# Two attentions of a decoder layer: one shared set of loops becomes two sets

**Trace summary.** The page is one execution under the profiler, slowest core; times in us unless marked ns, Lnnn a source line. Parts: engine busy times, 40 slices in busy tenths (PEclk is TensorE's granted clock), DMA queues, the critical chain, the costliest instruction groups (busy, mean ns, idle before and its releaser), DMA issues. The chain is left out here.

```text
span 1805.2 us, 25992 instructions
## 1 busy us (share of the span) xinstructions
PE 1543.5 (86%) x8898; PEld 1163.3 (64%) x8898; DVE 1039.5 (58%) x2284; ACT 642.7 (36%) x1528; POOL 437.4 (24%) x575
## 2 busy tenths in 40 slices
PE   6899989999995699738986787972999999999995
PEld 4677767777764487625654465651777777777773
DVE  2354544555564365526674767756766666666657
ACT  3344444444442211114553455544322222222212
POOL 1353443444443154315553000100000000000004
PEclk9999999999985799856676798986999999999997
DMA  4101101100000756232222520103221212222207
GB/s 163 36 1 60 60 3 60 60 26 35 25 25 29 248 169 184 91 100 52 60 71 82 198 47 24 24 24 118 92 70 65 67 63 67 67 69 69 70 13 187
DMA packets 74333, 134.06 MB, mean 74 GB/s; under 512 B 8662, under 2 KB 47592, under 8 KB 73448
## 3 DMA queue, kind: packets, MB, share of 16 engines
q1 hardware_dynamic: 72488, 124.16, 21.0%
q0 software_dynamic: 1728, 8.39, 2.4%
HBM read 94.78 MB, written 33.55 MB: 71 GB/s over the span
## 5 line engine op out<-in xcount | busy, mean ns | idle before, releaser
L1767 PE MATMUL ffn_GU<-x2h,ffn_hi 128*128 128x512 f32 x704 | 277.7, 394 | 3.4 <-issue 3.4
L1767 PE MATMUL ffn_GU<-x2l,ffn_hi 128*128 128x512 f32 x704 | 275.1, 391 | 0.0
L314 POOL TENSOR_TENSOR sa_probs<-sa_probs,sa_inverse 128x128 f32<-128x128 f32 (+3 forms) x256 | 179.2, 723 | 280.6 <-DVE sa_inverse L284 280.6
L249 ACT ACTIVATE sa_probs<-sa_S,sa_shift 128x128 f32<-128x128 f32 (+3 forms) x256 | 132.9, 524 | 197.9 <-DVE sa_shift L277 192.6
L236 DVE COPY sa_probs_t<-sa_T 128x128 f32<-128x128 f32 (+2 forms) x192 | 88.4, 487 | 182.2 <-PE sa_T L196 182.1
L475 PE MATMUL sa_projected<-xh,wh 128*128 128x512 f32 x384 | 162.4, 423 | 35.4 <-DVE xl L583 12.2
L1783 PE MATMUL Y<-ffn_hi,ffn_hh 128*128 128x512 f32 x352 | 144.3, 410 | 11.5 <-DVE ffn_raw L1997 3.9
L1876 ACT ACTIVATE ffn_gate<-ffn_GU,ffn_scales 128x512 f32<-128x512 f32 x44 | 30.4, 690 | 345.9 <-PE ffn_GU L1767 345.9
L1767 PEld LDWEIGHTS ffn_GU<-x2h,ffn_hi 128*128 128x128 f32 x704 | 132.7, 188 | 31.7 <-issue 3.6
L475 PE MATMUL sa_projected<-xh,wl 128*128 128x512 f32 x384 | 152.9, 398 | 0.0
L475 PE MATMUL sa_projected<-xl,wh 128*128 128x512 f32 x384 | 152.6, 397 | 0.0
(11 more groups left out here) (240 smaller groups left out, 3039.8 us busy)
## 6 DMA issues: line engine op xcount, KB each, us to landing
ffn_raw<-in_ffn SPq DMA_DIRECT2D x66, 512.0 KB, 3.7
wraw<-in_wqkv SPq DMA_DIRECT2D x24, 512.5 KB, 4.8
scratch_o_hi<-oh SPq DMA_DIRECT2D x8, 512.0 KB, 2.6
scratch_o_lo<-ol SPq DMA_DIRECT2D x8, 512.0 KB, 3.0
woraw<-in_wo SPq DMA_DIRECT2D x8, 512.0 KB, 4.9
oh_t<-scratch_o_hi SPq DMA_DIRECT2D x8, 512.0 KB, 4.7
ol_t<-scratch_o_lo SPq DMA_DIRECT2D x8, 512.0 KB, 6.0
x_t<-in_x SPq DMA_DIRECT2D x8, 512.0 KB, 6.4
```

The source lines that it names most:

```text
L249: act.activation(A.probs[:, s % RING, j, 0:n], A.S[:, j, 0:n], ACT.Exp, bias=A.shift[:, s % RING, j:j + 1], scale=-1.0, accum_out=A.sums[: ...
L314: last = pool.tensor_tensor(p, p, A.inverse[:, u % RING, j:j + 1].broadcast_to((P, n)), ALU.mult)
L1767: last = pe.matmul(bank, w[s][m][:, c * P:(c + 1) * P], x[:, c, at], start=(n == 0), stop=(n == len(terms) - 1))
```

**Starting point.**

| | before |
| --- | --- |
| median of 3 runs | 1804.22 us (1803.9 to 1808.05) |
| profiled execution | 1806.94 us |
| its span in the trace | 1805.2 us |
| TensorE (PE) busy | 1543.5 us, 86% |
| VectorE (DVE) busy | 1039.5 us, 58% |
| ScalarE (ACT) busy | 642.7 us, 36% |
| GpSimd (POOL) busy | 437.4 us, 24% |
| mean granted TensorE clock | 0.893 of full speed |

**Task.**

```python
# first attention: 32 heads of 32, 1024 tokens in 2 sequences of 512 (_L0_attn_ref)
q = (x @ Wq.T + bq).reshape(b, l, h, hd).transpose(0, 2, 1, 3)
k = (x @ Wk.T + bk).reshape(b, l, h, hd).transpose(0, 2, 1, 3)
v = (x @ Wv.T + bv).reshape(b, l, h, hd).transpose(0, 2, 1, 3)
scores = jnp.einsum('bhqd,bhkd->bhqk', q, k) / math.sqrt(hd)
causal = jnp.tril(jnp.ones((l, l), bool))
scores = jnp.where(causal, scores, -jnp.inf)
att = jax.nn.softmax(scores, axis=-1)
out = jnp.einsum('bhqk,bhkd->bhqd', att, v)
...
# second attention: 16 heads of 16 (_L0_xattn_ref), q, k, v from a reading of the residual, q and k turned by rope
scores = jnp.einsum('bqhd,bkhd->bhqk', q, k) / np.sqrt(HD).astype(np.float32)
scores = jnp.where(mask, scores, jnp.float32(-1e+30))
p = jax.nn.softmax(scores, axis=-1)
o = jnp.einsum('bhqk,bkhd->bqhd', p, v)
...
# the layer: attention, the second attention with its read and write, and a gated feed-forward
x = _layernorm(x + _L0_attn_ref(...), axis=-1)
x = _layernorm(x + _L0_xattn_ref(...), axis=-1)
x = _layernorm(x + _L0_ffn_ref(...), axis=-1)
```

**Patch.** The shared loops are replaced by `fused_*` for the first attention and `cross_*` for the second.

First attention: TensorE makes the scores of four heads in one block per unit, with one signal for the four; VectorE takes four minima in a row; the pieces of projection are 13 (the third product of a group is cut in three) and so fill 15 of 16 steps; VectorE's share of the projections comes right after the minima, and before the lifting.

Second attention: the probabilities are turned without normalisation. GpSimd makes the inverse sums (a power of -1) and spreads each over 32 columns, TensorE turns this tile, ScalarE copies it out of PSUM, and VectorE multiplies the output of the value products with it. ScalarE's copy of the output and VectorE's reciprocals go. The scores stay in pairs.

```diff
-def attention_buffers(sb, ps, sem, tag, split_out, out_banks):
+def attention_buffers(sb, ps, sem, tag):
 
...
     A.S = ps(f"{tag}_S", [P, H4, SEQ], F32)
...
+def fused_buffers(sb, ps, sem, tag):
+
+    A = attention_buffers(sb, ps, sem, tag)
+    A.O = ps(f"{tag}_O", [P, SEQ], F32)
+    A.probs_ready = sem(f"{tag}_probs_ready")
     A.out_hi = sem(f"{tag}_out_hi")
     A.out_lo = sem(f"{tag}_out_lo")
-    A.waits_met = sem(f"{tag}_dve_waits_met")
+    return A
+
+
+def cross_buffers(sb, ps, sem, tag):
+
+    A = attention_buffers(sb, ps, sem, tag)
+    A.spread = sb(f"{tag}_spread", [P, RING, H4, 32], F32)
+    A.inverse_t = sb(f"{tag}_inverse_t", [P, RING, P], F32)
+    A.ON = [ps(f"{tag}_ON{r}", [P, 2, P], F32) for r in range(2)]
+    A.spread_ready = sem(f"{tag}_spread_ready")
+    A.inverse_turned = sem(f"{tag}_inverse_turned")
+    A.inverse_lifted = sem(f"{tag}_inverse_lifted")
+    A.normed = sem(f"{tag}_normed")
     return A
 
...
+def score_products(pe, A, Q, g, u, heads):
+
+    b, qb = u // QB, u % QB
+    n, q0 = (qb + 1) * P, b * SEQ + qb * P
+    for term, (q, k) in enumerate(Q.terms):
+        for j in heads:
+            if term == 0:
+
+                since(pe, A.exp_done, g, H4 * UNITS, H4 * (u - 1) + j + 1)
+            at = 32 * j
+            last = pe.matmul(A.S[:, j, 0:n], q[at:at + 32, q0:q0 + P],
+                             k[at:at + 32, b * SEQ:b * SEQ + n], start=(term == 0),
+                             stop=(term == len(Q.terms) - 1), skip_group_check=True)
+    last.then_inc(A.scores_ready, 1)
+
+def turn_pair(pe, A, C, g, u, pair):
+
+    for j in (2 * pair, 2 * pair + 1):
+
+        if j >= 2:
+            since(pe, A.lifted_v, g, LIFTS_V, 3 * u + j - 1)
+        elif j == 0:
+            since(pe, A.lifted_v, g, LIFTS_V, 3 * u)
+        else:
+            since(pe, A.lifted_s, g, LIFTS_S, u)
+        for kc in range(u % QB + 1):
+            last = pe.transpose(A.T[:, j % 2, kc, :], A.probs[:, u % RING, j, kc * P:(kc + 1) * P], C.ident[:, :])
+        last.then_inc(A.turned, 1)
+
...
+def fused_tensor(pe, A, Q, before, C, g, ended=False, beside=nothing, inputs_ready=nothing, values_ready=nothing):
+
+    for s in range(PV_LAG if ended else UNITS):
+        late = None if ended and s >= T_LAG else behind(g, s, T_LAG)
+        if not ended:
+            inputs_ready(g, s)
+            score_products(pe, A, Q, g, s, range(H4))
+        for pair in range(2):
+            beside(2 * s + pair)
+            if late:
+                gt, u = late
+                pe.wait_ge(A.probs_ready, gt * 2 * UNITS + 2 * u + pair + 1)
+                turn_pair(pe, A, C, gt, u, pair)
+            if pair == 0 and (at := behind(g, s, PV_LAG)):
+                values_ready(*at)
+                go, u = at
+                since(pe, A.out_hi, go, UNITS, u)
+                since(pe, A.out_lo, go, UNITS, u)
+                value_products(pe, A, A.O[:, 0:P], go, u, Q.v if s >= PV_LAG else before.v)
+
...
+def fused_vector(dve, A, C, g, r, scale, out_hi, out_lo, out_free, ended=False, beside=nothing):
+
+    def inverses(s, pair):
+        heads = slice(2 * pair, 2 * pair + 2)
+        dve.wait_ge(A.exp_done, g * H4 * UNITS + H4 * s + 2 * pair + 2)
+        dve.reciprocal(A.inverse[:, s % RING, heads], A.sums[:, s % RING, heads]).then_inc(A.inverse_ready, 1)
+
+    for s in range(PV_LAG if ended else UNITS):
+        late = None if ended and s >= T_LAG else behind(g, s, T_LAG)
+        if not ended:
+            dve.wait_ge(A.scores_ready, g * UNITS + s + 1)
+            extrema(dve, A, C, s, range(H4), scale)
+        beside(2 * s)
+        if late:
+            for j in (0, 1):
+                lift(dve.tensor_copy, A, *late, j, dve)
+        if not ended:
+            inverses(s, 0)
+        if at := behind(g, s, PV_LAG):
+            (go, u), ro = at, r if s >= PV_LAG else 1 - r
+            dve.wait_ge(A.out_hi, go * UNITS + u + 1)
+            if u == 0:
+                out_free(go, ro)
+            where = slice(u * P, (u + 1) * P)
+            dve.tensor_tensor(out_lo[ro][:, where], A.O[:, 0:P], out_hi[ro][:, where].bitcast(F32),
+                              ALU.subtract).then_inc(A.out_lo, 1)
+        if not ended:
+            inverses(s, 1)
+        if late:
+            lift(dve.tensor_copy, A, *late, 2, dve)
+        beside(2 * s + 1)
+
+
+def fused_norm(pool, A, g, u):
+
+    n = (u % QB + 1) * P
+    for pair in range(2):
+        pool.wait_ge(A.inverse_ready, g * 2 * UNITS + 2 * u + pair + 1)
+        for j in PAIRS[pair]:
+            p = A.probs[:, u % RING, j, 0:n]
+            last = pool.tensor_tensor(p, p, A.inverse[:, u % RING, j:j + 1].broadcast_to((P, n)), ALU.mult)
+        last.then_inc(A.probs_ready, 1)
+
+
+def cross_tensor(pe, A, Q, before, C, g, ended=False):
 
     for s in range(PV_LAG if ended else UNITS):
         late = None if ended and s >= T_LAG else behind(g, s, T_LAG)
         for pair in range(2):
             if not ended:
-                scores(s, pair)
-            beside(2 * s + pair)
+                score_products(pe, A, Q, g, s, PAIRS[pair])
+            at = behind(g, s, PV_LAG) if pair == 0 else None
+            if at:
+                go, u = at
+                since(pe, A.normed, go, UNITS, u - RING + 1)
+                pe.wait_ge(A.spread_ready, go * UNITS + u + 1)
+                pe.transpose(A.ON[u % RING][:, 1, :], A.spread[:, u % RING].rearrange("p h n -> p (h n)"),
+                             C.ident[:, :]).then_inc(A.inverse_turned, 1)
             if late:
-                turn(*late, pair)
-            if pair == 0 and (at := behind(g, s, PV_LAG)):
-                values(*at, Q.v if s >= PV_LAG else before.v)
...
+def cross_scalar(act, A, g, ended=False):
 
     for s in range(PV_LAG if ended else UNITS):
+        if at := behind(g, s, PV_LAG):
+            go, u = at
+            since(act, A.normed, go, UNITS, u - RING + 1)
+            act.wait_ge(A.inverse_turned, go * UNITS + u + 1)
+            act.copy(A.inverse_t[:, u % RING, :], A.ON[u % RING][:, 1, :]).then_inc(A.inverse_lifted, 1)
         if not ended:
-            exps(s, 0)
-        beside(2 * s)
-        if not ended:
-            exps(s, 1)
-        if at := behind(g, s, PV_LAG):
-            (go, u), ro = at, r if s >= PV_LAG else 1 - r
-            act.wait_ge(A.pv_done, go * UNITS + u + 1)
-            if u == 0:
-                out_free(go, ro)
-            act.copy(out_hi[ro][:, u * P:(u + 1) * P], A.O[u % len(A.O)][:, 0:P]).then_inc(A.out_hi, 1)
-        beside(2 * s + 1)
+            since(act, A.inverse_ready, g, UNITS, s - RING + 1)
+            for pair in range(2):
+
+                since(act, A.turned, g, H4 * UNITS, H4 * (s - RING) + 2 * pair + 2)
+                exponentials(act, A, g, s, PAIRS[pair])
         if not (ended and s >= T_LAG) and (at := behind(g, s, T_LAG)):
             lift(act.copy, A, *at, H4 - 1, act)
...
+def cross_vector(dve, A, C, g, r, out, out_free, ended=False):
 
     for s in range(PV_LAG if ended else UNITS):
         late = None if ended and s >= T_LAG else behind(g, s, T_LAG)
         for pair in range(2):
             if not ended:
-                extrema(s, pair)
+                dve.wait_ge(A.scores_ready, g * 2 * UNITS + 2 * s + pair + 1)
+                extrema(dve, A, C, s, PAIRS[pair], 1.0)
             if late:
                 for j in ((0, 1), (2,))[pair]:
                     lift(dve.tensor_copy, A, *late, j, dve)
-            if pair == 1 and A.split_out and (at := behind(g, s, PV_LAG)):
-                (go, u), ro = at, r if s >= PV_LAG else 1 - r
-                dve.wait_ge(A.out_hi, go * UNITS + u + 1)
-                if u == 0:
-                    out_free(go, ro)
-                where = slice(u * P, (u + 1) * P)
-                dve.tensor_tensor(out_lo[ro][:, where], A.O[u % len(A.O)][:, 0:P], out_hi[ro][:, where].bitcast(F32),
-                                  ALU.subtract).then_inc(A.out_lo, 1)
-            if not ended:
-                inverses(s, pair)
-            beside(2 * s + pair)
-
-
-def attention_norm(pool, A, g, u):
-
-    n = (u % QB + 1) * P
-    for j in range(H4):
-        if j % 2 == 0:
-            pool.wait_ge(A.inverse_ready, g * 2 * UNITS + 2 * u + j // 2 + 1)
-        p = A.probs[:, u % RING, j, 0:n]
-        last = pool.tensor_tensor(p, p, A.inverse[:, u % RING, j:j + 1].broadcast_to((P, n)), ALU.mult)
...
+def cross_spread(pool, A, C, g, u):
+
+
+    pool.wait_ge(A.exp_done, g * H4 * UNITS + H4 * u + H4)
+    pool.tensor_tensor(A.inverse[:, u % RING, :], A.sums[:, u % RING, :], C.minus_one[:, :],
+                       ALU.pow).then_inc(A.inverse_ready, 1)
+    since(pool, A.inverse_turned, g, UNITS, u - RING + 1)
+    pool.wait_ge(A.inverse_ready, g * UNITS + u + 1)
+    each = A.inverse[:, u % RING, :].unsqueeze(2).broadcast_to((P, H4, 32))
+    pool.tensor_tensor(A.spread[:, u % RING, :, :], each, C.one[:, :, :], ALU.mult).then_inc(A.spread_ready, 1)
 
...
```

(122 more changed lines are left out.)

46 lines of the change are left out of this document (24 added, 22 removed).

**Predicted.** TensorE was taken as the first attention's limit, so only its time counts there. The terms 14 + 2 + 11 + 2 - 4 + 5 = 30 us won gave about 1774 us, 8 times in 10 between 1750 and 1794.

**After the run.** Faster: a run takes 2.9% less time than it did.

The kernel after took 1754.85 us (median of 4 runs, 1752.38 to 1759.69) and the kernel before, measured beside it, 1806.13 us. The ratio is 0.9714 with a 95% interval from 0.9682 to 0.9746: 2.9% faster. The profiled execution has a span of 1757.9 us, against 1805.2 us before, so 47.3 us less.

What follows compares the result with a forecast made beforehand.

Steps and rivals of the forecast that it cites:

- a second block of scores goes: First attention, TensorE: four heads run side by side as two do, saving 0.89 us in 16 units at 512 keys, 14 us.
- the small blocks: First attention, score blocks: 0.1 us won per unit at 128 keys, 2 us; 0.2 and 0.5 at 256 and 384, 11 us.
- VectorE's new order: First attention: projection bank emptied right after the minima, and a piece of projection in a group's last unit, 2 us won.
- the charge too small: First attention, last group without projections: VectorE and ScalarE start only after all four exponentials of the unit before, 4 us lost.
- the step that failed: Second attention: normalisation on GpSimd leaves the path, where TensorE's weight loads waited 17.5 us; 5 us won net.
- the granted clock of 0.71: Second attention: TensorE counted as busy 27 of 30 us at this clock, VectorE 20 of 30.
- The rival: The single signal per unit leaves TensorE waiting 1 us in each of 64 units, ending at 1838 us; slower had chance 0.07.

**Why the prediction was right in its direction and range, and wrong in its second half.**

I had predicted 1774 us (1750 to 1794) and it took 1754.85 us. The direction and the range held. In the first attention two errors of some 20 us cancelled, and in the second, to which I had given 5 us, 26.4 us came for a reason that I had not named. That the total stayed in the range is in part luck. The gain came in two halves: in the first attention the scores of four heads run side by side on TensorE in the time of two (0.90 against 0.89 us at 512 keys), and in the second VectorE no longer stands idle ahead of its reciprocals (20.9 us), which also kept TensorE's clock low (0.68 against 0.89).

**First attention: the mechanism was right, the total partly luck.** I said that TensorE sets the time under the projections, that four heads in four groups of rows run side by side as two do, and that a second block of scores goes. I summed 29 us for it with 4 us lost, 25 us; the stage gave 23.5 us. With one transposition on all rows put between the two pairs, the stage went from 487.4 to 544.5 us and the kernel to the time of before, so without the overlap there is no gain: it is the main cause in this half.

**Its size, by terms.** I had held the small blocks back: at 128 and 256 keys I took the weight loads for the limit and counted 0.1 and 0.2 us per unit. Four heads at 256 keys took 0.56 us, as long as the two before (0.55 us), so the whole second block went there too. A pair's block before took 0.48 us at 128 keys, 0.55 at 256 and 0.89 at 512; with some 0.7 us for 384 that is 2.6 us in four units and 42 us in 64, an estimate from these rows. TensorE's busy time in the stage fell by 47.1 us, from 486.0 to 438.9. Its idle time rose by 23.6 us, from 24.9 to 48.5, and that left 23.5 us. About half of the new idle time is ahead of the transposes, which wait for VectorE's lifts behind four minima (0.7 us before, 12.3 us after), and half ahead of the projections (16.7 us before, 28.8 us after), which wait for the projection bank to be emptied. I had expected the reverse there, 2 us won from VectorE's new order. With the pairs apart the idle time was still 44.0 us, so it comes from the rest of the rewrite; which part of it (the order on VectorE, the single signal, the cut of the projection) was not tried by itself.

**The last group: the charge too small, and the work that went counted more.** I charged 4 us for minima and exponentials that now wait for all four of the unit before, in the group without projections. New idle time did come: behind the last product of a projection TensorE idled 4.2 us before and 11.3 us after. But its busy time there fell from 54.5 to 40.4 us, and the stretch became shorter, 58.7 to 51.7 us. It ran at 1.2 GHz for most of the time and was busy all of it before (4.00 of 4 us in each stretch from 532 to 560 us), so what was taken from it there counted more than at full clock. The kernels with the first attention of before took 55.5 to 58.7 us in this stretch, so of the 7.0 us up to 3 can be scatter.

**Second attention: the step that failed.** I put the gain down to GpSimd's product leaving the path and took 5 us net. With GpSimd's product left out of the kernel before, TensorE waiting for the exponentials in its place, the kernel took 1.0004 of its time: nothing gained. What mattered was a thing that I had read only as a swap of one small operation for another: VectorE's reciprocals. They stood in its queue between two pairs' work, and VectorE stood idle for 20.9 us ahead of them, nearly all of it for exponentials. With these reciprocals alone put back in the kernel after, their result unused, 25 us of the gain were lost again: the idle time ahead of them was 21.4 us, and the second attention went from 135.9 to 155.8 us. That the reciprocals left VectorE's queue is the main cause in this half.

**How 21 us off the busiest engine came to count: about half by the clock.** I used the granted clock of 0.71 as a given, and it was a result. In the kernel before, TensorE was for example busy 2.85 of 4 us at full clock, and the next 12 us ran at 0.50, 1.2 GHz; the mean clock of the stage was 0.68. In the kernel after it was 0.89: TensorE was busy 3.24 us or more in every 4 us between 850 and 922 us, and the clock stayed at 1.00. (The Trainium skill, page "TensorE: Matmul & The Clock Gate", Part 1, puts it as "the default state is throttled, and activity releases the throttle"; these rows agree in that the clock fell behind a less busy stretch and came back while TensorE was busy.) When exactly it falls these rows do not settle: in the kernel after it fell once more, from 836 to 847 us, and with the reciprocals put back it stayed at 1.00 through one stretch of 2.86 busy us of 4 and fell behind another of 2.81. That the clock costs time is shown by the kernel before with two matmuls of 512 columns added ahead of every wait for GpSimd: more work, VectorE's waits for exponentials as long as before (16.8 against 16.7 us from 839 us on), and it was 15 us faster, with the clock at 1.00 from the second cycle of four units (128 to 512 keys) on, and such a cycle in 17.8 instead of about 19.8 us. At full clock the returned reciprocals cost 1.3 us in such a cycle (17.4 against 16.1 us), some 10 us in 8 cycles; with the clock falling, up to 6 us in one.

**The rival.** I had named a single signal that leaves TensorE waiting for the last exponential, 1838 us in the end. In the first attention TensorE's weight loads for the scores waited 2.6 us for exponentials before and 0.2 us after. The waits that grew are for VectorE's lifts and for the emptying of the projection bank.

**Open.** Putting the reciprocals back returned about 20 of 26.4 us in the profiled executions, and 25 us by the medians. It brought back the wait and 10.5 us of VectorE's own work together, so how much of this is the wait and how much the work stays open. So do the some 6 us left, and whether GpSimd's product would cost anything once VectorE no longer stands still: with it left out of the kernel before the clock was as low as ever (0.63).

**What to carry to other kernels.**

Read the granted clock beside TensorE's busy share: an engine that is busy 4.00 of 4 us at 0.50 may be slow because it was too idle just before. There a small operation on another engine that waits in order ahead of the work that feeds TensorE can cost the kernel nearly as much time as it takes and waits (25 us for 10.5 and 21.4 us here), though that engine is not the busiest, and taking out the wait that TensorE itself names may bring nothing. And blocks of matmuls on different rows that stand together in the source ran side by side here, while one transposition on all rows between them ended that. A gain on the busiest engine is to be set against the idle time that the new order brings: of 47 us of work taken from TensorE, half came out as time.

**What the hardware showed that I had not expected.**

- Matmuls on free rows started ahead of ones that stand before them in the source: two blocks of six matmuls of 32 rows and 512 columns, written one behind the other, took 0.91 us together (one block alone took 0.89 us before), and the second block's first terms lie with the first's. The Trainium skill, page "TensorE: Matmul & The Clock Gate", Part 3, has matmuls start and end in program order; the measurement differs and decides.
- Weight loads did not limit twelve short matmuls: at 128 keys, twelve with 128 columns took 0.50 us where the two pairs' blocks stand in a row (440.17 to 440.67), and six took 0.48 us before (456.57 to 457.05).
- Work added to TensorE gained time: 128 matmuls more in the second attention, 15 us less.
- GpSimd took 1.0 us for a power of 4 elements in each of 128 partitions (32.2 us for 32 of them), longer than for a product of 128 elements in each (0.4 us); it is idle 124.6 us ahead of them, so it does not count here.
